# A graph layer with experts: the weights' order in memory, and earlier slots for expert splits and contexts

### Which function is being tuned?

```python
xn = layernorm(x)                                    # 6250 nodes x 256
msg = einsum('ni,rio->rno', xn, Wr)[rel, src] * norm # 16 relations, 100000 edges sorted by dst
gnn = segment_sum(msg, dst)
q, k, v = split(xn @ Wqkv)                           # 8 heads of 32
k = softmax(k, over all nodes)
context = einsum('nhd,nhv->hdv', k, v)
gate = sigmoid(gelu(xn @ Wg1 + bg1) @ Wg2 + bg2)
x = x + gnn + (q @ context * gate) @ Wproj + bproj
t = layernorm(x)
x = x + t + sum over top 2 of 8 experts of weight_e * (gelu(t @ w1[e] + b1[e]) @ w2[e] + b2[e])
```

### What was edited?

`later` used to lie over the high halves of all four chunks (`[half, chunk, ...]`). Memory is now ordered `[chunk, half, ...]`, and `later` is put behind `front`, so over the third and fourth chunk alone. Chunks 4 and 5 no longer wait for the contexts on ScalarE, only for the relation matmuls; chunks 6 and 7 wait for the contexts. The key rows' parts come in slots 0 to 3 instead of 0 to 4. The splits move from slots (0,7), (1,0), (1,2), (1,3) to (0,2), (0,3), (0,6), (0,7) on ScalarE, and from (0,7), (1,0), (1,4), (1,5) to (0,3), (0,4), (0,7), (1,0) on VectorE, where they now stand behind the contexts' steps of their slot. `finish_context` and its two matmul groups go from slot 5 to 4; `head_contexts` and the query steps from 6 to 5. The loads and their order on SyncE are untouched.

```diff
--- before.py
+++ after.py
@@ -110,8 +110,10 @@
 
         xres = sb("xres", [P, NT, C], F32)
         with ExitStack() as begun:
+            front = sb("front", [P, 2 * 2 * CC * WC * C], F32, begun)
             later = sb("later", [P, 2 * SLOTS, KVW], F32, begun)
-        wreg = sb("wreg", [P, 2, 4, CC, WC, C], F32R)
+        weights = sb("wreg", [P, 4, 2, CC, WC, C], F32R)
+        wreg = weights[:].rearrange("p n h c r o -> p h n c r o")
         raw = sb("raw", [P, 2, CC * WC * C], F32)
         stg = sb("stg", [P, RING, C], F32)
         wproj = sb("wproj", [P, 2, CC, C], F32R)
@@ -977,6 +979,8 @@
                 for part in PARTS_OF_SLOT.get(s, ()) if i == 0 else ():
                     exps(part)
                 if (i, s) == SPLITS[0]:
+                    act.wait_ge(gnn_mm, 8 * NT)
+                if (i, s) == SPLITS[2]:
                     act.wait_ge(ctx_mm, HELD + REST)
                 if (i, s) in SPLITS:
                     split_hi(4 + SPLITS.index((i, s)))
@@ -1080,7 +1084,7 @@
                         TURN_HI=TURN_HI, WEIGHT=WEIGHT, COMB_HI=COMB_HI, COMBT_ACT=COMBT_ACT, LAYER1=LAYER1)
                 if isinstance(i, int) and i + s > 0:
                     beside(i, s)
-                if isinstance(i, int) and (i, s) == (0, 6):
+                if isinstance(i, int) and (i, s) == (0, 5):
                     query_high()
 
             run(slot_of, NP, TAIL_GROUPS)
@@ -1722,14 +1726,14 @@
                     if i == 0 and s > 0:
                         for part in PARTS_OF_SLOT.get(s, ()):
                             shifts(part)
-                    if (i, s) in SPLITS_LOW:
-                        split_lo(4 + SPLITS_LOW.index((i, s)))
+                if isinstance(i, int) and (i, s) == (0, 4):
+                    finish_context()
                 if isinstance(i, int) and (i, s) == (0, 5):
-                    finish_context()
-                if isinstance(i, int) and (i, s) == (0, 6):
                     head_contexts()
                     query_low()
                     dve.memset(halves(c3[:]), 0.0).then_inc(c3_clear, 1)
+                if isinstance(i, int) and (i, s) in SPLITS_LOW:
+                    split_lo(4 + SPLITS_LOW.index((i, s)))
 
             run(slot_of, NP, TAIL_GROUPS)
 
@@ -2074,10 +2078,10 @@
                 if isinstance(i, int) and i == 0 and s > 0:
                     for part in PARTS_OF_SLOT.get(s, ()):
                         contexts(part)
-                if isinstance(i, int) and (i, s) == (0, 5):
+                if isinstance(i, int) and (i, s) == (0, 4):
                     context_turn()
                     context_values()
-                if isinstance(i, int) and (i, s) == (0, 6):
+                if isinstance(i, int) and (i, s) == (0, 5):
                     query_context()
 
             with pe.If(far > 0):
@@ -2098,9 +2102,9 @@
 FAR_MASKED = 30 + 8
 
 
-PARTS_OF_SLOT = {0: (0, 1), 1: (2,), 2: (3,), 3: (4,), 4: (5,)}
-SPLITS = ((0, 7), (1, 0), (1, 2), (1, 3))
-SPLITS_LOW = ((0, 7), (1, 0), (1, 4), (1, 5))
+PARTS_OF_SLOT = {0: (0, 1), 1: (2, 3), 2: (4,), 3: (5,)}
+SPLITS = ((0, 2), (0, 3), (0, 6), (0, 7))
+SPLITS_LOW = ((0, 3), (0, 4), (0, 7), (1, 0))
 WHOLE = 2
 
 
```

### What does the profiler show before the change?

One profiled execution on the slowest core, in us unless ns is written; L12 is line 12 of the kernel. 1 busy time (PEld: TensorE's weight loads), 2 busy tenths in 40 slices (PEclk: granted clock), 3 DMA queues, 4 the chain that ended last, 5 costly groups with the idle time before them and its releaser, 6 DMA issues.

```text
span 1604.7 us, 31747 instructions
## 1 busy us (share of the span) xinstructions
PE 1562.9 (97%) x10509; PEld 1434.4 (89%) x10509; DVE 1342.7 (84%) x3391; ACT 964.9 (60%) x2156; POOL 1023.5 (64%) x1109
## 2 busy tenths in 40 slices
PE   6999999999999999998799999999999999999998
PEld 4788888888888888887699999999999999999998
DVE  7978665488888888884689999999999999999985
ACT  4454222255665656563667776777667777677764
POOL 3543322477777777756877777677777777777730
PEclk9999999999999999999999999999999999999999
DMA  8577665588888888888433333343333333334320
GB/s 275 209 259 261 237 258 226 211 303 272 282 287 297 280 270 285 287 262 301 154 110 104 118 106 109 106 118 102 101 113 106 119 103 101 113 104 117 108 56 10
DMA packets 127076, 290.50 MB, mean 181 GB/s; under 512 B 21271, under 2 KB 49724, under 8 KB 126914
## 3 DMA queue, kind: packets, MB, share of 16 engines
q1 hardware_dynamic: 86068, 177.19, 30.1%
q0 software_dynamic: 39952, 110.13, 25.1%
q10 hardware_dynamic: 894, 1.16, 0.2%
HBM read 149.49 MB, written 138.90 MB: 180 GB/s over the span
## 4 chain that ended last, share of the span: by engine, by line
PE 86%; DVE 7%; issue 3%; ACT 2%; POOL 1%; DMA 1%; SPq 0%; DVEq 0%; ACTq 0%; POOLq 0%
PE bank L1767 67%; PE bank L1970 3%; PE bank L1971 3%; PE bank L1811 2%; PE bank L1812 2%; PE bank L1822 1%; PE bank L1922 1%; POOL stg L799 1%; PE bank L1966 1%; DVE ml L1552 1%; DVE xres L1682 1%; DVE ht L1668 1%; PE bank L2008 1%; PE bank L1777 1%; PE bank L2020 1%
## 5 line engine op out<-in xcount | busy, mean ns | idle before, releaser
L799 POOL DMA_INDIRECT stg<-table,idxcur x495 | 553.7, 1119 | 214.2 <-issue 139.7
L1767 PE MATMUL bank<-wreg,xt 128*128 128x512 f32 x2352 | 581.0, 398 | 5.3 <-DVE wreg L1151 2.8
L1767 PEld LDWEIGHTS bank<-wreg,xt 128*128 128x128 f32 x2352 | 435.2, 190 | 94.2 <-DVE stg L1193 2.6
L685 POOL DMA_INDIRECT raw<-table,idxa x297 | 302.3, 1018 | 87.7 <-issue 77.1
L1767 PE MATMUL bank<-tt,wreg 128*128 128x256 f32 (+1 forms) x2400 | 317.5, 282 | 1.3 <-DVE tt L1618 1.3
L1767 PE MATMUL bank<-wreg,ht 128*128 128x256 f32 x2352 | 313.1, 282 | 0.2 <-DVE ht L1668 0.2
L1767 PEld LDWEIGHTS bank<-tt,wreg 128*128 128x128 f32 x2400 | 294.5, 189 | 4.2 <-issue 1.7
L1767 PEld LDWEIGHTS bank<-wreg,ht 128*128 128x128 f32 x2352 | 291.9, 189 | 0.4 <-DVE ht L1668 0.4
L1066 ACT ACTIVATE raw<-bank,cols 128x256 f32<-128x256 f32 (+1 forms) x400 | 164.5, 462 | 95.0 <-PE bank L1767 95.0
L1193 DVE COPY stg<-bank 128x512 f32<-128x512 f32 x196 | 133.5, 686 | 100.3 <-PE bank L1767 99.4
L1552 DVE SCALAR_TENSOR_TENSOR ml<-stg,nrm,mh 128x256 fp32r<-128x256 f32 x455 | 195.2, 478 | 11.6 <-ACT mh L1010 11.6
(11 more groups left out here) (244 smaller groups left out, 2131.6 us busy)
## 6 DMA issues: line engine op xcount, KB each, us to landing
table<-stg SPq DMA_DIRECT2D x196, 512.0 KB, 3.9
kv_d<-kvs SPq DMA_DIRECT2D x49, 256.5 KB, 4.9
xt_d<-xt SPq DMA_DIRECT2D x49, 256.0 KB, 4.6
xtp<-xt_d SPq DMA_DIRECT2D x24, 512.0 KB
stg<-table,idxcur POOLq DMA_INDIRECT x495
sk<-kv_d SPq DMA_DIRECT2D x24, 256.5 KB, 5.6
out_x<-xres SPq DMA_DIRECT2D x24, 256.0 KB
xres<-in_x POOLq DMA_DIRECT2D x23, 256.0 KB, 4.2
```

The source lines that it names most:

```text
L685: pool.indirect_dma_start(ring_a[:, r * EARLY + j, :], None, table[0:LIMIT, :], bass.IndirectOffsetOnAxis(ap=idxa[:, at:at + 1], axis=0)). ...
L799: pool.indirect_dma_start(stg[:, (s % 4) * SUP + j, :], None, table, bass.IndirectOffsetOnAxis(ap=idxcur[:, at:at + 1], axis=0)).then_inc( ...
L1767: mm = pe.matmul(dst, stat(a, c), mov(b, c), start=(n == 0), stop=(n == 3 * chunks - 1))
```

### How long did it take before?

| | before |
|---|---|
| median of 3 runs | 1610.66 us |
| profiled execution, its own time | 1606.58 us |
| its span | 1604.7 us |
| TensorE matmul busy | 1562.9 us (97%) |
| VectorE busy | 1342.7 us (84%) |
| ScalarE busy | 964.9 us (60%) |
| GpSimd busy | 1023.5 us (64%) |
| HBM traffic over the span | 180 GB/s |

### Faster or slower?

The edit hardly moved the run time (+0.46%).

The changed kernel takes 1617.15 us (median of 10 runs, 1613.46 to 1621.6) where the kernel before takes 1609.79 us beside it (10 runs, 1607.25 to 1610.95). The ratio is 1.0046, 95% interval 1.0034 to 1.0058: 7.4 us slower.

The account below looks back on a forecast made before the run. GpSimd's row gathers were taken to set the pace until gapless TensorE work from about 800 us; 5 us lost less 3 to 5 us regained, say 0.4 us on 1610.66 us, gave 1611 us, range 1605.5 to 1615.5 us.

Parts of the forecast that it names:

- the stretch between the first phase and the saturated stage: From near 726 us to about 800 us; the kernel's end was to move by as much as the first saturated slot.
- ScalarE would want the chunk before it had landed: First expert chunk, issued at 741.03 us, lands about 754.3 us; ScalarE wants it in slot 2, before slot 3's messages.
- slot 3's messages would be 7.7 us late: On ScalarE, messages that began at 748.49 us begin near 756.2 us, after the chunk's landing and 1.9 us more.
- the new memory order is worth nothing: New order of weights in memory changes no instruction's size, so it was given no worth.
- splits moved early give something back: Expert splits of 1.88 us (ScalarE) and 2.28 us (VectorE) leave the second pair; with fewer stretched gathers, some 5 us.
- slot 8's first gather 5 us later: On GpSimd, the ninth slot's first gather near 765.5 us instead of 760.62 us.
- The contexts' turn and values ahead of the sums of slot 4: TensorE also waits for the context's turn before the sums of slot 4; no size given.
- 3 to 5 us won back over the next twenty gathers: GpSimd's twenty gathers after the ninth slot's first regain about 3 to 5 us of the 5 us delay.
- its two priced items: Two of four gather collisions with VectorE splits, about 1.2 us each, and the first expert matmul's wait of 1.34 us.
- some 5: Total gain in us claimed for the stretch from fewer gather collisions and the first expert matmul's shorter wait.
- zero to plus 2 us: Remainder of the delay after the gathers' regain, taken as 0.4 us on the median of 1610.66 us.
- The way to slower that the prediction named: Chunk waits in slots 2, 3, 6 and 7 add up, second pair regains nothing: plus 5 us, 1615.7 us; chance 0.27 for slower by over 0.2%.

### Why was the prediction wrong: two waits put into the gathers' chain, and little given back?

The forecast was 1611 us, no change to speak of, with a range of 1605.5 to 1615.5 us; the kernel took 1617.15 us beside 1609.79 us before, 0.46% slower.

**The main cause.** In the first pair of tiles GpSimd's row gathers wait for TensorE's sums four slots earlier, and these for ScalarE's messages. The change puts two waits into that chain. First, ScalarE now splits the first expert chunk in slot 2, and sits idle 5.91 us until its load has landed; the messages of slot 3 come 31.1 us after the first phase's end in place of 22.2 us. With the same early splits reading rows already on the chip, the kernel took 1609.99 us, a ratio of 1.0011 in place of 1.0046: 5.6 us of 7.4 us. With the splits early and all of the contexts' steps in their old slots the same wait cost 6.1 us (1.0032 with it against 0.9994 without). Second, the contexts' finish stands in slot 4, ahead of the delayed sums of slot 4 on TensorE, whose matmuls run in program order. With the first wait gone, putting the finish and the query steps back into slots 5 and 6 gave another 5.3 us (1.0011 to 0.9978). The sums of slot 4 came 36.8 us after the first phase's end with the early finish and 33.2 us without. How much of the 5.3 us is the finish and how much the query steps moved with it is not shown. The Trainium skill, page "TensorE: Matmul & The Clock Gate", section "Step-by-step: what each phase is for", says that matmuls stay in program order and that only weight loads are pulled ahead; the traces agree, for with only the contexts' steps moved early the sums began at 767.59 us although their messages were there at 758.8 us.

**The two costs do not add.** With only the splits moved early the kernel is 0.32% slower, with only the contexts' steps moved early 0.45%, with both 0.46%. Each part delays the same sums of slot 4, from 32.1 us after the first phase's end to 41.8 and 38.7 us, and together to 40.7 us. So taking back either part alone leaves most of the loss. The kernels without the landing wait, one of them 0.22% faster than before, leave out the weights that the first splits should read: no kernel here that computes the whole layer is faster than the one before.

**What the prediction had right.** That the stretch between the first phase and the saturated stage decides: the first expert matmul came 7.5 us later and the end of the span 7.5 us, both counted from the first phase's end. That ScalarE would want the chunk before it had landed, about 28 us after the first phase's end: the split began after 29.3 us. That slot 3's messages would be 7.7 us late: they were 8.9 us late. That the new memory order is worth nothing: alone it gave a ratio of 1.0004 (0.999 to 1.0017). That splits moved early give something back: with the landing wait gone and all of the contexts' steps early, splits in the early slots gave 1.0011 and in the old slots 1.0045. With the contexts' steps in their old slots no such gain is clear (0.9994 against 1.0004, with intervals that overlap).

**The first wrong term: slot 8's first gather 5 us later.** It was 8.6 us later (42.9 against 34.3 us), 3.6 us more than forecast. The landing came 1.3 us later than estimated. The sums of slot 3, four matmuls, took 1.79 us in place of 1.03, and the last part of the contexts, twelve matmuls, 3.81 us in place of 2.77, while the granted clock was 0.87 and 0.70: 1.8 us that the sum did not hold. The other 0.5 us is not told apart. The contexts' turn and values ahead of the sums of slot 4, 3.4 us from the messages' end to the sums, were named in the prediction without a price of their own; its 9.3 us from slot 3's messages (756.2 us) to the gather (765.5 us) leave room for them.

**The second wrong term: 3 to 5 us won back over the next twenty gathers.** From slot 8's first gather to the first expert matmul it was 29.7 us before and 28.7 us after, 1.1 us less. In four other kernels with early splits it was 27.9 to 29.0 us, so 0.8 to 1.9 us less; with the splits in their old slots and the contexts' steps early it was 32.9 us, which no run explains. Already on paper the gain was too large: its two priced items, two collisions of 1.2 us and a wait of 1.34 us, add up to 3.7 us and not to "some 5". Two of the four gathers that VectorE's splits stretch did leave the second pair, but the other two took 3.02 and 2.69 us where the four before took 2.15, 2.69, 2.04 and 2.23 us; over a usual 0.95 us that is 3.8 us against 5.3 us, only 1.5 us less. The wait of the first expert matmul shrank by 0.85 us, from 1.34 to 0.49 us. TensorE's granted clock was down to 0.50 from 790 to 794 us, and there the twelve matmuls of the projection took 2.51 us, which took 1.76 us before. One group of six matmuls of sums took 2.90 us at a low clock in both kernels, so that cost is not new. GpSimd issued most of these gathers one right after another, 0.30 us apart, in both kernels, so there was little idle time left in which it could have caught up.

**The step that failed** is therefore the remainder, "zero to plus 2 us": 5 us lost less 3 to 5 us won back. Measured it was 8.6 us less 1.1 us, 7.5 us. The mechanism was named rightly, and both terms were mis-sized, the cost by 3.6 us and the gain by 2 to 4 us. The way to slower that the prediction named, chunk waits on ScalarE with nothing regained (1615.7 us), came nearest, but it names only half of the cause: with only the contexts' steps moved early, and no such wait, the kernel was as slow (1.0045).

**What was not the cause.** The profiled execution ended its first phase 6.6 us later than that of the kernel before. Other kernels with the same first phase and the same memory order ended theirs at 728.3 to 731.1 us, and the memory order alone, which ended its own 4.8 us later than the kernel before, was not slower. So most of the 6.6 us varies between executions. Of the kernel before there is one profiled execution, the earliest of all (726.3 us); a share of up to 2.7 us for the memory order is not excluded by its interval.

### What carries over to other kernels?

Work moved earlier on an in-order engine is paid for with whatever it then waits for: before an early slot is used, ask when its last input lands, and count the time from there for everything behind it in the queue. Here a split that waits 5.91 us for a load held the gathers' whole ring, because ScalarE's messages stood behind it. Steps that no one needs yet belong behind those that release the pacing engine: the contexts' finish put back behind the sums of slot 4, with the query steps put back too, was worth 5.3 us. If two moved groups delay the same step, test each alone and both together: here they cost 0.32% and 0.45% alone and 0.46% together, so neither number says what taking that group back would give.

### What did the runs show of the hardware?

The indirect gathers on GpSimd, 0.95 us as a rule, took 2.69 and 3.02 us while VectorE subtracted two 128x2048 float32 operands (2.28 us). From 725 to 810 us, in all eight profiled executions, every gather of 1.89 us or more overlapped such a subtraction. Further behind, where these subtractions are over, some gathers still take 2.2 to 2.5 us beside shorter operations of VectorE (at 829.8 us before: 2.51 us), so the subtraction is not the only thing that goes with a long gather. The Trainium skill, page "SBUF — State Buffer", section "SBUF: two separate sides", says that an operation on VectorE with two operands there and one on GpSimd that reads exclude each other for a whole instruction; the numbers fit that, and no run here took the subtraction alone away.

The end of the same first phase lay anywhere from 728.3 to 732.9 us in executions of kernels that do not differ in it, and the kernel before took 1603.97 to 1616.07 us in 31 runs. Distances from a landmark in the same execution showed where the time was lost: 7.5 us of the 14.1 us between the two spans. They too are good to about 1 us: 32.1 and 33.1 us to the sums of slot 4 in two kernels that are equally fast.
